# A macaron block on eight cores: the query left at its own length, its length put into the output norm's eps, and a new order of all engines

## The chip, the cores and the metric

One Trainium2 chip, eight cores, each running the same program on its own batch row. The metric is the device time of the slowest core in microseconds (us), lower is better.

## The reference, cut to what matters

The input is 8 rows of 256 tokens with 256 features. Each row goes through half a feed-forward net (layer norm, Hadamard transform, gated product of width 1024, Hadamard transform, product back), an attention block, and the same net again. The attention block has 16 heads of 128 features; each token has one query, four keys and four values a head:

```python
q = short_conv(h @ Wq.T, conv_q)            # four taps, then silu
k = short_conv(h @ Wk.T, conv_k); v = short_conv(h @ Wv.T, conv_v)
q = q / max(norm(q), 1e-12); k = k / max(norm(k), 1e-12)
log_alpha = -exp(A_log) * softplus(g_raw + dt_bias)     # a decay for every feature
# in chunks: u solves a triangular system; o = SCALE * (q*exp(G) @ S + attn @ u); S is carried on
rstd = rsqrt(mean(o * o) + 1e-5)
o = o * rstd * onorm_w * sigmoid(gate)
out = o @ Wo.T
```

The output o is linear in q. So with q left unnormalised, at length n, o is n times too large, and rsqrt(mean(o * o) + 1e-5 * n * n) gives the same product o * rstd.

## The kernel before, in words

**Tiling.** The heads are taken in eight pairs (s = 0 to 7). Features stand on the 128 partitions; the free axis holds two heads of 256 tokens, 512 columns. The 256 tokens of a head are cut into 8 chunks of 32 tokens with four keys each, so a pair has 16 blocks u of 128 rows (token and key). The blocks u = 8*hb + c belong to half hb (head) and chunk c.

**A pair's work, by name of its functions.** TensorE (PE) projects (project_k for the four keys and, as b = 4, the query; project_v; decay; gate). ScalarE (ACT) takes the last tap (tap_k, tap_v), VectorE (DVE) adds the other three (conv_k, conv_v, three steps m of two halves each), ACT applies silu into KQ (silu_k) or V (silu_v). DVE sums the decay (softplus, add_up) and forms distances (distance), ACT their exponentials (factors). GpSimd (POOL) and DVE multiply keys and query by these factors (level, levels), PE multiplies the blocks (products, four quarters q of five levels l), DVE and ACT copy the results (evacuate, keep). From them the inverses are built (rows or row, unfold, join, turn, place, first, second, third, fourth). The recurrence then runs over the chunks, for both halves: rhs on PE, rhs on DVE (tile Rs), solve on PE, solve on ACT (Us), update on PE, update on DVE (S). read_out forms the output of two chunks in PSUM; out_square, out_root and out_scale on ACT normalise it into ot; turn_out and output on PE, gated and output on DVE add it to the stream x1.

**The query's norm.** square (ACT, line 1571) squares the query's 512 columns into sq. total (PE, line 870) multiplies sq by a matrix of ones, so that every partition of a bank gets the sum over the 128 features, [128, 512]. clamp (DVE, 2189) takes the maximum with 1e-24 into rn. root (ACT, 1578, two steps) makes it to the power -1/2 by Ln and Exp. scale (DVE, 2196) multiplies the query in KQ by it and raises the semaphore v_kq. distance with l = 2, query and levels on DVE and level on POOL wait for v_kq. In the output norm, out_root (1764) adds 1e-5 as the bias of its Ln; ss holds the mean squares of four blocks of 128 tokens, one column each.

**Order.** Each engine runs a hand-laid list of calls: some 40 to 140 calls ahead of the rounds, a loop over p = 2 to 7 whose body handles parts of the pairs p, p - 1, p - 2 and p - 3, and a list behind it for the last pairs (last = 7) and the second feed-forward net (net.*). PE's loop starts at line 1118, DVE's at 2520. Two PSUM banks (0 and 1) are shared by the projections, norm sums, transposes, gates and outputs in the order of a table, bank_uses (line 536), and three accumulators by acc_uses (573); who takes a bank waits for who had it before. ACT changes between two function tables (Silu, and Ln with Exp) by loads written into its list: 12 ahead of the rounds, 6 in the body, 6 behind. Weights are loaded by SyncE in a fixed order as the projections free them.

## Time and profile before

| | us |
|---|---|
| runs | 697.82, 703.13, 737.12 (median 703.13) |
| the profiled execution, its own time | 691.86 |
| its span, first to last instruction, slowest core | 690.1 |
| spans of the eight cores | 675.3 to 690.1 |

The profile shows the slowest core, core 1. PE is TensorE's matmuls, PEld its weight loads, DVE VectorE, ACT ScalarE, POOL GpSimd. Busy times of one engine count overlapping instructions once. A product of fp32 operands appears as two records of a matmul and two of a load. "issue" is time in which an engine waited for nothing that the profile shows. Line 791 is the helper that issues nearly all products, 2132, 2135, 1474 and 1475 those of DVE and ACT, so that tiles tell what an instruction is.

### The profile page before, as it was taken

The numbers are of one execution on the slowest core, as the hardware profiler recorded it, in microseconds if no ns is written. First come the engines' busy times: TensorE is split into PE (matmuls) and PEld (weight loads), VectorE is DVE, ScalarE is ACT, GpSimd is POOL, SyncE is SP. The second block draws the span as 40 slices with busy tenths as digits, with TensorE's granted clock in tenths as the row PEclk, the third lists the DMA queues.
The fourth block names the chain that finished last, engine by engine and source line by source line (L and its number), as shares of the span: only waits on it lengthen the run. The fifth ranks groups of instructions, "written<-read, shape, count | busy, mean of one in ns | idle before, by whom it ended". The sixth has DMA issues, their size and how long they took to land.

```text
span 690.1 us, 24769 instructions; the slowest of 8 cores (675.3 to 690.1 us)
## 1 busy us (share of the span) xinstructions
PE 613.1 (89%) x10522; PEld 499.0 (72%) x10522; DVE 514.3 (75%) x1258; ACT 467.5 (68%) x1092; POOL 260.2 (38%) x442
## 2 busy tenths in 40 slices
PE   8986886779999899989997999899989979889998
PEld 7774764567877687767776877687767767678777
DVE  3649889986789669977997899689978767731342
ACT  3248767876768768778877878688877566634362
POOL 2020362753464325634543554255443805220000
PEclk9998787877889879999999999899999989965799
DMA  8711031130101301130112001300020000400000
GB/s 239 231 38 62 31 85 40 32 86 26 33 17 41 86 18 33 40 88 9 42 40 88 23 27 40 88 3 1 2 88 3 2 3 3 139 3 1 1 1 16
DMA packets 17678, 31.97 MB, mean 46 GB/s; under 512 B 1952, under 2 KB 6816, under 8 KB 17440
## 3 DMA queue, kind: packets, MB, share of 16 engines
q1 hardware_dynamic: 17568, 30.39, 14.7%
q8 instruction: 83, 1.36, 0.8%
q14 instruction: 27, 0.22, 0.1%
HBM read 30.12 MB, written 0.26 MB: 44 GB/s over the span
## 4 chain that ended last, share of the span: by engine, by line
PE 65%; ACT 17%; DVE 9%; issue 6%; POOL 2%; DVEq 0%; POOLq 0%; ACTq 0%
PE bank L791 55%; PE bank L210 4%; DVE acc L2135 3%; PE bank L667 3%; PE bank L883 2%; ACT acc L1474 1%; DVE Rs L2135 1%; ACT Ztc L1474 1%; ACT Ztf L1474 1%; PE bank L892 1%; ACT kdT L1474 1%; ACT Us L1474 1%; ACT L1909 1%; ACT rn L1475 1%; POOL kexp L2855 1%
## 5 line engine op out<-in xcount | busy, mean ns | idle before, releaser
L2135 DVE SCALAR_TENSOR_TENSOR acc<-bank,vc,acc 128x255 f32<-128x255 f32 (+2 forms) x432 | 179.9, 474 | 16.1 <-ACT acc L1474 15.9
L2132 DVE TENSOR_TENSOR X<-KQ,Fl 128x640 f32<-128x640 f32 x128 | 105.7, 849 | 2.2 <-PE bank L791 1.9
L791 PE MATMUL bank<-X 128*32 128x20 f32 (+3 forms) x4096 | 87.4, 214 | 18.0 <-issue 15.3
L791 PEld LDWEIGHTS bank<-X 128*32 128x32 f32 x4096 | 71.5, 120 | 36.9 <-issue 26.2
L2855 POOL TENSOR_TENSOR kdec<-KQ,Fe 128x256 f32<-128x256 f32 x64 | 54.3, 868 | 106.4 <-PE bank L892 97.3
L791 PE MATMUL bank<-xT,WK 128*128 128x256 f32 x320 | 83.9, 410 | 9.2 <-ACT kdT L1474 3.3
L1474 ACT ACTIVATE acc<-bank,vc 128x256 f32<-128x256 f32 x144 | 60.6, 475 | 43.4 <-PE bank L791 42.7
L791 PEld LDWEIGHTS bank<-xT,WK 128*128 128x128 f32 x320 | 62.5, 206 | 21.0 <-issue 11.8
L791 PE MATMUL bank<-xT,WV 128*128 128x256 f32 x256 | 71.1, 427 | 6.7 <-DVE acc L2135 2.2
L2885 POOL COPY X<-KQ 128x640 f32<-128x640 f32 x32 | 27.4, 855 | 129.4 <-PE bank L791 75.1
L1474 ACT ACTIVATE Us<-bank 128x128 f32<-128x128 f32 x128 | 35.0, 275 | 56.5 <-PE bank L791 55.7
L791 PEld LDWEIGHTS bank<-xT,WV 128*128 128x128 f32 x256 | 52.5, 216 | 16.2 <-issue 8.7
L2135 DVE SCALAR_TENSOR_TENSOR Rs<-V,knT,bank 128x128 f32<-128x128 f32 x112 | 38.2, 343 | 29.3 <-PE bank L791 28.8
L2855 POOL TENSOR_TENSOR kexp<-KQ,Fe 128x256 f32<-128x256 f32 x64 | 48.2, 778 | 22.5 <-PE bank L791 22.5
L791 PE MATMUL bank<-Us,kdT 128*128 128x128 f32 x224 | 50.7, 315 | 5.1 <-ACT Us L1474 2.8
L791 PE MATMUL bank<-Rs,Ztf 128*128 128x128 f32 x224 | 49.7, 309 | 5.7 <-DVE Rs L2135 5.6
L791 PE MATMUL bank<-S,kexp 128*128 128x128 f32 x224 | 52.4, 321 | 2.0 <-DVE S L2135 1.0
L791 PEld LDWEIGHTS bank<-Us,kdT 128*128 128x128 f32 x224 | 37.6, 204 | 13.9 <-ACT Us L1474 10.8
L2911 POOL TENSOR_TENSOR LZ<-LZ,LT 128x15 f32<-128x15 f32 (+7 forms) x105 | 43.3, 412 | 8.2
L2135 DVE SCALAR_TENSOR_TENSOR S<-S,egl,bank 128x128 f32<-128x128 f32 x96 | 32.8, 344 | 17.6 <-PE bank L791 16.3
L791 PEld LDWEIGHTS bank<-Rs,Ztf 128*128 128x128 f32 x224 | 36.2, 200 | 13.3 <-DVE Rs L2135 10.5
L791 PEld LDWEIGHTS bank<-Zc,E 32*32 32x32 f32 (+1 forms) x1792 | 37.7, 114 | 11.1 <-ACT Ztf L1474 4.6
(209 smaller groups left out, 1247.9 us busy)
## 6 DMA issues: line engine op xcount, KB each, us to landing
WK<-in_wk SPq DMA_DIRECT2D x40, 256.0 KB, 2.6
WV<-in_wv SPq DMA_DIRECT2D x32, 256.0 KB, 4.1
wu<-in_wu SPq DMA_DIRECT2D x8, 512.0 KB, 6.6
WO<-in_wo SPq DMA_DIRECT2D x8, 256.0 KB, 3.5
wdh<-in_wd SPq DMA_DIRECT2D x1, 1024.0 KB, 11.6
WF<-in_wf SPq DMA_DIRECT2D x8, 128.0 KB, 2.6
WG<-in_wg SPq DMA_DIRECT2D x8, 128.0 KB, 3.7
cs<-in_cst SPq DMA_DIRECT2D x1, 536.5 KB, 14.8
```

Source lines behind the costliest of these rows:

```text
L210: return e.matmul(o, l, r, start=start, stop=stop, skip_group_check=True)
L667: return e.matmul(o, l, r, start=start, stop=stop, skip_group_check=True)
L791: return e.matmul(o, l, r, start=start, stop=stop, skip_group_check=True)
L883: ins = e.transpose(o[:, P * c:P * c + P], V[:, s % 2, 4 * q + c, :], ident)
L892: ins = e.transpose(o[:, P * c:P * c + P], kdec[:, c, :], ident)
L1474: return e.activation(o, i, f, scale=scale)
L1475: return e.activation(o, i, f, bias=bias, scale=scale)
L2132: return e.tensor_tensor(o, a, b, op)
L2135: return e.scalar_tensor_tensor(out=o, in0=a, scalar=sc, in1=b, op0=op0, op1=op1)
L2855: return e.tensor_tensor(o.rearrange("p u (g i t) -> p (u g) i t", g=4, i=R), kq[:, g0:g0 + 8, 0:R, :], f.unsqueeze(2).broadcast_to([P, 8, ...
L2885: e.tensor_copy(X0[:, :, 0:40], kk.rearrange("p g i t -> p g (i t)")).then_inc(g_copy, 1)
L2911: e.tensor_tensor(LZ[:, j + 1:16, 0:cc], LZ[:, j + 1:16, 0:cc], tmp, SUB).then_inc(g_row, 1)
```

## The change

The sums of squares go to four columns of a bank in place of 512: 16 products, each with 32 tokens of sq as the stationary block and one column of ones. Product u writes 32 output rows and one column, so that the sums stand as the output's rows do: tokens on partitions, one column for each of the four blocks that ss has. clamp makes of them the eps, max(sum, 1e-24) * 1e-5 * 128, into the new tile qe. The functions root and scale go, with their semaphores. add_eps (DVE) adds qe to ss between out_square and out_root, and out_root has no bias any more. What waited for v_kq waits for the silus of all five (a_k), distance with l = 2 for nothing. The lists of PE, ACT, DVE and POOL, bank_uses and acc_uses are laid anew. Table loads: 10 ahead of the rounds, 6 in the body, 8 behind.

```diff
+        qe = sb("qe", [P, 4, 4])
...
-                mm(o[:, :], ones, sq[:, :]).then_inc(p_norm, 1)
+                for u in range(16):
+                    g, n = (u % 8 + 2 * (u // 8)) % 4, 2 * (u % 8 // 4) + u // 8
+                    ins = mm(o[half(g), n:n + 1], sq[:, 32 * u:32 * u + 32], ones[:, 0:1])
+                ins.then_inc(p_norm, 1)
...
-            def root(s, k):
...
-                    w.wait_ge(a_osq, nth(s, 1, j or 0))
-                    act(rs[:, n], ss[:, n], ACT.Ln, bias=eps_c, scale=1.0 / P).then_inc(a_ms, 1)
+                    w.wait_ge(v_ss, nth(s, 1, j or 0))
+                    act(rs[:, n], ss[:, n], ACT.Ln, scale=1.0 / P).then_inc(a_ms, 1)
...
             def clamp(s):
...
-                w.wait_ge(v_sp, every(s, 1))
-                e.tensor_scalar(rn[:, 0, :], bank[bank_use["norm", 0, s][0]][:, :], 1e-24, None, MAX).then_inc(v_max, 1)
-
-            def scale(s):
...
-                tt(c, c, rn[:, 0, :].rearrange("p (g t) -> p g t", t=8), MUL).then_inc(v_kq, 1)
+                e.tensor_scalar(qe[:, s % 4, :], bank[bank_use["norm", 0, s][0]][:, 0:4], 1e-24, 1e-5 * P, MAX,
+                                MUL).then_inc(v_max, 1)
+
+            def add_eps(s, j=None):
...
+                w.wait_ge(v_max, every(s, 1))
+                w.wait_ge(a_osq, nth(s, 1, j or 0))
+                n = slice(0, 4) if j is None else slice(2 * j, 2 * j + 2)
+                tt(ss[:, n], ss[:, n], qe[:, s % 4, n], ADD).then_inc(v_ss, 1)
...
-                elif l == 2:
-                    w.wait_ge(v_kq, every(s, 1))
-                else:
+                elif l > 2:
                     w.wait_ge(a_F, nth(s, 12, 3 + 2 * (l - 3) + 1))
...
-                w.wait_ge(v_kq, every(s, 1))
+                w.wait_ge(a_k, every(s, 5))
```

The parts of the loop bodies that the prediction speaks of, one call after another. PE from the products of the second quarter on:

```
before: products(p-1,1,4) turn_out(p-3) project_v(p-1,2) gate(p-1) join(p-2,0) output(p-3) join(p-2,1)
        products(p-1,2,0..2) project_v(p-1,3) products(p-1,2,3..4) first(p-2,0) ... third(p-2,0) total(p)
        turn_v(p-2,2) ... products(p-1,3,3) solve(p-2,0,0) products(p-1,3,4)
after:  products(p-1,1,4) gate(p-1) turn_out(p-3) join(p-2,0) output(p-3) join(p-2,1) project_v(p-1,2)
        products(p-1,2,0..1) project_v(p-1,3) first(p-2,0) ... products(p-1,3,2) third(p-2,1)
        products(p-1,3,3) total(p) products(p-1,3,4) fourth(p-2,1) update(p-2,0,0)
```

PE in the recurrence: before `solve(p-3,0,5) products(p-1,0,2) update(p-3,0,5) solve(p-3,1,5)`, after `solve(p-3,0,5) solve(p-3,1,5) products(p-1,0,2) products(p-1,0,3) update(p-3,0,5) update(p-3,1,5)`. ACT: after, `tap_k(p,4) out_square(p-3) keep(p-1,0) spread(p-2,0) out_root(p-3,0)`. DVE: after, `evacuate(p-1,0,3) conv_k(p,4,2) add_eps(p-3) levels(p-1,1,4)`, and at the end of the body `evacuate(p-1,3,0) evacuate(p-1,3,1) clamp(p)`; before, the clamp stood between evacuate(p-1,2,2) and evacuate(p-1,2,3). ACT ahead of the rounds, after: `silu_k(0,4)`, the load of the Ln and Exp table, `factors(0,0)`, `factors(0,1)`, `square(0)`; before, the silu was followed by silu_v(0,0), square(0), tap_k(1,0), silu_v(0,1), the load, factors(0,1) and the two steps of root.

## Rows read from the trace of the kernel before

**Rows 1.** The page: busy share by engine, instruction queue, chain's shares by engine.
```profile
PE 613.1 (89%) x10522; PEld 499.0 (72%) x10522; DVE 514.3 (75%) x1258; ACT 467.5 (68%) x1092; POOL 260.2 (38%) x442
...
q8 instruction: 83, 1.36, 0.8%
...
PE 65%; ACT 17%; DVE 9%; issue 6%; POOL 2%; DVEq 0%; POOLq 0%; ACTq 0%
```

**Rows 2.** Busy time by stretch: stretch, length, engines' busy us (instructions), granted clock, DMA.
```profile
40.00:120.00 80.00, 63.09 (x708) 47.71 (x707) 66.05 (x149) 57.89 (x109) 24.59 (x33) 0.80 0.19 56
120.00:550.00 430.00, 387.77 (x7669) 316.68 (x7668) 360.80 (x870) 329.06 (x769) 210.39 (x378) 0.92 0.13 38
550.00:690.00 140.00, 125.44 (x1962) 103.65 (x1960) 67.69 (x202) 69.44 (x192) 20.84 (x24) 0.84 0.06 21
345.00:414.00 69.00, 62.07 (x1276) 51.29 (x1277) 60.81 (x148) 54.94 (x131) 33.67 (x60) 1.00 0.15 45
...
610.00:620.00 10.00, 9.29 (x122) 7.26 (x121) 2.74 (x8) 4.86 (x11) 0.00 (x0) 0.50 0.01 2
```

**Rows 3.** The chain in order of time: start, us, what; the round's load.
```profile
362.76 1.28 ACT L1909
...
430.18 1.28 ACT L1909
...
499.12 1.28 ACT L1909
```

**Rows 4.** Waits between 120 and 550 us: total, times, longest.
```profile
PE bank L791 <- issue: 14.7, 14, 2.2
...
DVE rn L2194 <- PE bank L791: 9.3, 6, 2.1
```

**Rows 5.** Instructions by shape: busy us of all, mean ns of one, idle before.
```profile
L791 PEld LDWEIGHTS bank<-X 128*32 128x32 f32 x4096 | 71.5, 120 | 36.9 <-issue 26.2 <-DVE Pd L2253 3.6 <-DVE X L2132 1.5
...
L791 PE MATMUL bank<-X 128*32 128x20 f32 x2048 | 29.5, 195 | 0.8 <-issue 0.8
...
L791 PE MATMUL bank<-sq,cs 128*128 128x512 f32 x16 | 11.9, 836 | 2.9 <-ACT sq L1475 1.3 <-DVE acc L2135 0.9
L1475 ACT ACTIVATE rn<-rn,cs 128x512 f32<-128x512 f32 x16 | 11.6, 725 | 0.2
...
L1475 ACT ACTIVATE rn<-rn 128x512 f32<-128x512 f32 x16 | 10.1, 629 | 3.1 <-DVE rn L2194 3.0
```

**Rows 6.** PE in order of time, one round: start, us, instruction, count, idle before.
```profile
371.15 1.16 PE L791 MATMUL bank<-X 128*32 128x60 f32 x92 [2.21 <-issue]
...
380.46 1.12 PE L791 MATMUL bank<-sq,cs 128*128 128x512 f32 x2
...
384.79 0.45 PE L791 MATMUL bank<-X 128*32 128x20 f32 x32
```

**Rows 7.** DVE in order of time, the same round.
```profile
381.62 0.69 DVE L2194 TENSOR_SCALAR rn<-bank 128x512 f32<-128x512 f32 x1 [1.14 <-PE bank L791]
382.23 0.23 DVE L2253 COPY_PREDICATED Pd<-cs,bank 128x80 f32<-128x80 uint32 x1
...
392.72 0.69 DVE L2132 TENSOR_TENSOR KQ<-KQ,rn 128x512 f32<-128x512 f32 x1
393.32 0.17 DVE L2309 TENSOR_SCALAR Cn<-LA 128x16 f32<-128x16 f32 x1
393.44 0.69 DVE L2132 TENSOR_TENSOR rn<-C 128x512 f32<-128x512 f32 x1
```

**Rows 8.** ACT in order of time: the fifth tap and the last square's sum.
```profile
356.16 0.82 ACT L1474 ACTIVATE acc<-bank,vc 128x256 f32<-128x256 f32 x2
...
357.79 0.24 ACT L1761 ACTIVATION_READ_ACCUMULATOR ot<-bank 128x1 f32 x1
```

**Rows 9.** The start in order of time: the first query's silu on ACT.
```profile
63.72 0.63 ACT L1475 ACTIVATE KQ<-acc 128x512 f32<-128x512 f32 x1
```

**Rows 10.** The start in order of time: POOL's first copy of keys and query.
```profile
71.10 1.24 POOL L2885 COPY X<-KQ 128x640 f32<-128x640 f32 x1 [26.71 <-DVE KQ L2132]
```

More of the change, by code:

```diff
@@ L1464, in delta_tensor @@
             net.down(0, 7)
+            net.gate_up(1, 7)
             net.down(1, 4)
@@ L2048, in delta_scalar @@
             shift(last)
+            keep(last, 3)
+            place(last, 0)
             solve(last - 1, 0, 5)
-            place(last, 0)
+            solve(last - 1, 1, 5)
             place(last, 1)
```

1139 lines of the change are left out of this document (559 added, 580 removed), and 50 rows, old and new, of the table OUT_BANK.

## The prediction

> **What bounds the kernel now.** I read the page's first part, then the stretches (busy time by stage), the chain of work that ended last, the waits, the instructions by shape and last the order of time of single rounds. Over the span PE is busy 89%, DVE 75%, ACT 68% and POOL 38% [rows 1]. That average hides the stages. Between 120 and 550 us, where three head pairs are in flight at once, PE is busy 387.8 of 430 us, DVE 360.8 and ACT 329.1, at a mean granted clock of 0.92; after 550 us DVE and ACT fall to half, and PE alone stays near 90% [rows 2]. The table load of line 1909 stands once in each round of the order and marks its length: 362.76, 430.18 and 499.12 us, so 67.4 and 68.9 us a round [rows 3]. In one round at full clock (345 to 414 us) PE works 62.1 of 69.0 us, DVE 60.8 and ACT 54.9 [rows 2]. So PE is the first bound and DVE stands just behind it; ACT has slack, but it stands inside the recurrence (solve, update), whose steps PE waits for. In the waits of the 430 us the biggest idle time of PE goes to "issue", 14.7 us, in which nothing that the profile shows was awaited [rows 4].
>
> **What goes.** Per head pair, of which there are eight:
> - PE: the product of all ones with the squares, two records of 128x512, 11.9 us for eight, so 1.49 us each [rows 5]; at full clock 1.12 us [rows 6].
> - DVE: the clamp on 512 columns and the multiplication of the query, 0.69 us each as durations, but each holds the queue for about 0.6 us: the clamp begins at 381.62 and what follows at 382.23, the multiplication at 392.72 and the next at 393.32 [rows 7]. Together 1.21 us.
> - ACT: Ln and Exp over 512 columns, 0.63 and 0.72 us [rows 5], 1.35 us together. They share their rows with the decay's, which stay; so 8 of the 16 go.
> - Waits: in six of the eight pairs DVE stands before the clamp until PE has done the sums, 9.3 us in all [rows 4], 1.14 us in the round I follow [rows 7]. Now the sums stand ahead of the last product of the fourth quarter, and the clamp behind a copy that needs that product, so this wait goes.
>
> **What comes.**
> - PE: 16 products with a stationary block of 32 columns and one moving column; I expect two records each as everywhere here, 32 in all. The nearest shape in the trace, 128x20 with the same block, has 2048 records in 29.5 us busy, which is 64 groups of 32 at 0.46 us [rows 5], and 0.45 us in the round [rows 6]. The 16 go round the four strips of 32 output rows as those do. I take 0.46: PE gains 1.49 - 0.46 = 1.03 us a pair. The other end: every weight load alone, 32 times the 120 ns of the row of loads [rows 5], 3.84 us, which would be a loss of 2.35 us. I take the lower one since the shape, strips and loads are the same.
> - The Trainium skill, "TensorE: Matmul & The Clock Gate", section "Wait — 56ns, not 53.3ns?", says that matmuls never start less than about 25 ns apart however narrow they are; by that rule 32 records would need 0.8 us (an estimate from the page), 0.34 more than the row, and eight pairs would give back 2.7 us of the sum. The trace disagrees for this shape: 14 ns a record in groups that use the four strips [rows 5].
> - DVE: the clamp on four columns and the addition add_eps, nearest a 128x16 operation of 0.17 us that holds the queue 0.12 us [rows 7]. Two of them 0.3 us. DVE gains 1.21 - 0.3 = 0.9 us a pair, and up to 1.14 us of wait.
> - A new wait: add_eps waits for the squares of the output norm on ACT. On ACT these stand right behind the tap of the fifth projection. Four squares with their sums ended 1.05 us after that tap did (356.98 to 358.03) [rows 8]; on DVE one pair of tap additions (0.87 us) stands between. So DVE may stand 0.2 to 0.4 us, and behind it are the level 4 factors of the second quarter and then the products that read them. Bounds: 0 if ACT is early, 1.05 us if it is late by all its squares; I take 0.2. ACT's own Ln waits for add_eps, with the evacuation and one copy between: nothing.
> - Table loads: 12 ahead of the rounds, 6 in each and 6 behind before; 10, 6 and 8 after. The count stays 54 at 1.28 us [rows 3]. Nothing.
> - eps without a bias, four columns in ss, the wait for a_k in place of v_kq: nothing beyond the above.
>
> **The order.** All five queues get new lists (SP's alone stays, its transfers being triggered by the same counts of projections). I can't price each swap. Bounds: PE idles 42.2 us in the 430 [rows 2]; no order gives more than that back, and a poor order could lose as much again. In the round I see two movements with a reason. The third value projection moves from ahead of the joins to between the second join and the products of the third quarter, where PE stood 2.21 us with nothing to wait for [rows 6]; and several solves of the two halves now stand side by side, so that each half's copy on ACT has the other's product as cover. I take zero for the order as such in the main case, and a third of the idle for a rival.
>
> **The sum**, against the profiled execution's own 691.86 us (span 690.1 and 1.8 us around it):
> - Six rounds: each gives between PE's 1.03 and DVE's 0.9 + 1.14 - 0.2 = 1.8 us. Both engines are near 90%, so neither value alone can hold. I take 1.3: 7.8 us.
> - The start: POOL waits 26.7 us for the first query and begins its copies at 71.10, the silu of that query began at 63.72 and ended at 64.35 [rows 9, 10]. Without the norm there stand between them a table load (1.28) [rows 3] and the factors, one Exp of 512 columns and two smaller ones, which I put at two rows of 0.63 [rows 5], and the handing over: about 67.5, 3.6 us earlier. Until 120 us DVE is busy 66 of 80 us [rows 2], so its own work doesn't eat this. I take 3.5 (bounds 0 and 5). This covers the first two pairs, whose savings fall there.
> - The end: the last pair has no norm left to save in the end stretch, and add_eps stands on the path twice: +0.3 us (bounds -3 and +3 for the order).
> - -7.8 - 3.5 + 0.3 = -11.0 us: 680.9 us, 1.6% less. The shown runs are 697.82, 703.13 and 737.12 (median 703.13); of the profiled one and the lower two the middle is 697.82, 0.9% above the profiled. So I carry the ratio over: 697.82 x 0.984 = 686.8, which I give as 687.
>
> **Rivals** (on the profiled execution's scale, in brackets on that of 697.82).
> - PE alone decides (B). For it: the chain of work that ended last is 65% PE [rows 1]. Then only 6 x 1.03 us count, the earlier start is eaten by PE's order, +0.3: 686.0 (691.9). Against it: PE's idle times are set by DVE and ACT too.
> - The order closes idle time (C). For it: 42.2 us of it, a third in one "issue" stall a round that a moved projection could cover. 6.2 us of work, 14.0 us of idle, 3.5 at the start, -0.3: 23.4 us less, 668.5 (674.2). Against it: the list of before was packed the same way by the look of the dense stretch from 390 to 414.
> - Slower: PE's stream of instructions runs dry (D). In each round PE stands with all inputs ready after the joins' two bursts of 128 records, 2.21 us in the one I follow [rows 6]. The page counts 83 packets of instructions with 1.36 MB [rows 1]. The 16 products turn 4 records into 64 and stand among products of the same kind, between the two last of the fourth quarter. If this makes a second stall of 2.21 us in seven pairs, 15.5 us come on top: 696.4 (702.4), slower than before. It decides from 11.0/7 = 1.6 us a pair. Against it: 60 more in a round of some 2600 is 2%, and long projections stand close by. The Trainium skill, "Runtime: NRT & Kernel Launch", section "Instruction fetch mechanics", says instructions come in blocks of 256 and that crossing a block is mostly hidden; by it the stall would be nearly nothing and D out, but this trace has its 2.21 us, so D keeps a chance.
> - The change doesn't do what it says (E): the 16 loads go one by one at 120 ns, so 3.84 us stand in place of 0.46: 8 x 3.38 = 27 us more, 707.9 (714). Against it: the row of 128x20.
>
> Not a case of its own: in the end stretch the granted clock is 0.50, the lower of its two levels, all through 610 to 620 us, where PE is busy 9.29 of 10 us with the recurrence's small products [rows 2]. An order that keeps PE fuller there could remove some of it, and one with more holes could lengthen it. It belongs to C and to the edges of the range.
>
> **How the numbers follow.** A 0.42, B 0.23, C 0.20, D 0.12, E 0.03. This kernel's measurement can tell about 2% from no change; that is 678.0 and 705.7 on the profiled scale. Faster by over 2%: nearly all of C (0.19), a third of A (0.14; its own range is 674 to 687) and 0.02 of B: 0.35. Slower by over 2%: E and a quarter of D, whose stall may be longer than one: 0.07. Between: 0.58. The range reaches from a little under C to a little over D on the scale of 697.82: 672 to 704.
>
> **What would show it.** Right: a table load that marks the rounds every 66.2 us in place of 67.4 at full clock; the 32 records of the sums within 0.5 us; no wait of DVE at the clamp; POOL's first copy near 67.5; add_eps waiting less than 0.4 us. B: rounds of 66.4 with DVE's idle time grown by what it saved. C: PE over 92% in the rounds, the stall after the joins gone. D: "issue" at line 791 up by 1.6 us or more a round near the sums. Wrong altogether: a longer round, above all a solve or update that waits over 1 us for ACT behind a table load.

## The result, and the profile after

The changed kernel took 664.58 us (median of 664.92, 659.26, 667.33 and 664.23), the kernel before beside it 700.48 us (697.82, 703.13, 737.12 and 697.49). The ratio is 0.948, with a 95% interval of 0.936 to 0.960: faster. The forecast of 687 us and its range from 672 us both lie above that.

The page of the changed kernel, its engines, its instruction queue and its chain, against [rows 1]:

```profile
PE 591.7 (89%) x10762; PEld 490.2 (74%) x10762; DVE 508.5 (77%) x1259; ACT 457.2 (69%) x1076; POOL 258.9 (39%) x442
...
q8 instruction: 85, 1.39, 0.9%
...
PE 62%; DVE 18%; ACT 12%; issue 6%; POOL 0%; DVEq 0%; ACTq 0%
```

PE lost 21 us of busy time, DVE 6 and ACT 10. The eight wide products were 11.9 us of PE's part [rows 5], and the narrow ones took 4.2 us in their place. The slowest core of before stood at half clock for 92 us, that of after for 65, so a part of the rest is the same work at a higher granted clock.

Stretches of its slowest core (busy us by engine and instructions, granted clock, DMA), to be held against [rows 2]:

```profile
40.00:120.00 80.00, 58.37 (x768) 45.68 (x766) 63.73 (x145) 54.61 (x104) 25.38 (x34) 0.85 0.20 56
120.00:530.00 410.00, 374.06 (x7836) 311.24 (x7836) 358.34 (x875) 324.07 (x762) 210.13 (x378) 0.94 0.14 40
530.00:663.00 133.00, 121.79 (x1975) 101.47 (x1973) 66.61 (x199) 67.41 (x191) 18.88 (x22) 0.83 0.07 22
369.00:432.00 63.00, 59.28 (x1313) 49.73 (x1309) 58.40 (x144) 52.99 (x128) 34.94 (x59) 1.00 0.17 49
603.00:619.00 16.00, 15.10 (x172) 12.52 (x176) 3.21 (x11) 8.31 (x32) 0.00 (x0) 0.71 0.00 1
```

The dense part is 20 us shorter and its clock stands at 0.94 in place of 0.92. PE idles 35.9 of 410 us, before 42.2 of 430: a little less, no more. In a round at full clock PE now works 59.3 of 63 us. And in the end stretch, where the clock was 0.50 throughout, it is 0.71 here.

One table load of each round, on ACT in order of time (start, us):

```profile
276.74 1.28 ACT L1912 ACT_TABLE_LOAD   x1
...
341.88 1.28 ACT L1912 ACT_TABLE_LOAD   x1
...
409.38 1.28 ACT L1912 ACT_TABLE_LOAD   x1
...
476.76 1.28 ACT L1912 ACT_TABLE_LOAD   x1
```

Rounds of 65.1, 67.5 and 67.4 us on this core, against 67.4 and 68.9 [rows 3]. The first is one without half clock; in the second, PE stood 2.3 us behind the first join (the longest "issue" below) and then ran at half clock; in the third the granted clock was 0.81 from 439 us on.

Waits from 120 to 530 us (total, times, longest), against [rows 4], and the new work by shape (busy us of all, mean ns of one), against [rows 5]:

```profile
PE bank L793 <- issue: 13.9, 15, 2.3
...
DVE ss L2128 <- ACT ot L1752: 0.2, 1, 0.2
```

```profile
L793 PE MATMUL bank<-cs,sq 128*32 128x1 f32 x256 | 4.2, 176 | 0.7 <-ACT kdT L1476 0.7
...
L2190 DVE TENSOR_SCALAR qe<-bank 128x4 f32<-128x4 f32 x8 | 1.4, 177 | 0.8 <-PE bank L793 0.8
...
L2128 DVE TENSOR_TENSOR ss<-ss,qe 128x4 f32<-128x4 f32 x7 | 1.3, 191 | 1.0 <-ACT ot L1752 1.0
```

"Issue" is nearly what it was (14.7 before), DVE's wait at the clamp is gone from the rounds, and the addition waited once, 0.2 us. The sums of a pair take 4.2/8 = 0.53 us of PE. The two small DVE operations take 0.18 and 0.19 us each.

Where the time went is best read from milestones. For every kernel below I took, from its one profiled execution, the starts of named calls on each of the eight cores, and the time that the clock records show at half clock between them. "Start" ends at the last solve of the first half of pair 0, "five rounds" at that of pair 5, "last pairs" at that of pair 7. All are means over the cores, in us, the half clock in brackets; the 28 to 30 us behind them hardly change. The medians take in every execution; in some, whatever the kernel, the cores of one die or of both show a granted clock of 0.81 for 100 us or more and run longer, and the intervals given further down leave the slower of these out.

| kernel | median, (before beside it) | start | five rounds | last pairs | mean span |
|---|---|---|---|---|---|
| before | 700.5 | 207.2 (19) | 340.1 (19) | 107.5 (46) | 683.3 |
| after | 664.6 (700.5) | 201.3 (27) | 330.9 (15) | 94.6 (22) | 655.8 |
| old_order_new_work | 750.9 (709.4) | 214.1 (40) | 374.1 (88) | 110.7 (50) | 727.5 |
| load_moved | 742.9 (709.4) | 215.5 (41) | 378.0 (89) | 110.8 (50) | 732.9 |
| norm_off_path | 747.2 (709.4) | 218.5 (44) | 371.2 (61) | 111.2 (52) | 729.6 |
| new_order_old_work | 679.6 (709.4) | 212.1 (21) | 332.4 (3) | 91.5 (18) | 665.0 |
| eps_early | 732.1 (701.6) | 212.6 (37) | 363.1 (67) | 110.3 (48) | 714.5 |
| wait_filled | 739.5 (701.6) | 217.8 (46) | 367.3 (68) | 110.0 (50) | 723.7 |
| scale_late | 716.4 (701.6) | 209.0 (19) | 355.1 (35) | 107.5 (45) | 700.0 |
| turn_first | 679.0 (701.6) | 205.9 (17) | 329.4 (9) | 94.7 (23) | 658.9 |
| before_narrow | 741.2 (702.7) | 220.8 (44) | 364.1 (61) | 106.9 (44) | 720.3 |
| sums_and_wide | 735.6 (702.7) | 216.0 (30) | 360.8 (40) | 109.2 (46) | 714.6 |
| before_new_tail | 696.7 (702.7) | 213.7 (24) | 342.4 (20) | 91.7 (19) | 676.6 |
| after_and_wide | 670.9 (702.7) | 211.0 (17) | 329.7 (5) | 88.6 (11) | 658.2 |
| before_both | 730.6 (700.0) | 218.3 (29) | 360.6 (32) | 106.6 (44) | 715.0 |
| before_narrow_covered | 756.6 (700.0) | 220.9 (47) | 390.1 (101) | 105.7 (41) | 745.3 |
| after_uncovered | 692.3 (700.0) | 208.7 (18) | 338.3 (28) | 92.0 (16) | 668.0 |
| after_total_back | 680.6 (700.0) | 208.2 (18) | 331.5 (12) | 93.1 (18) | 661.8 |
| before_shift | 704.3 (705.0) | 212.5 (26) | 342.0 (23) | 108.1 (47) | 690.9 |
| after_shift | 670.6 (705.0) | 208.6 (22) | 330.7 (17) | 93.1 (18) | 661.4 |

So the 27.5 us between the mean spans are 5.9 in the start, 9.2 in five rounds and 12.9 in the last pairs, less 0.5 behind them. A linear fit through the 160 core spans of the table, with a constant for each kernel, gives 0.39 us for each us at half clock and 0.08 us for each us at 0.81 (an estimate; it leaves 2.3 us of scatter). The 0.81 falls mostly into the start. There it stood for 71 us in the mean of before (four cores for 128 to 149 us, four for none) and on no core of after, whose 37 us of it lie later; in the kernels measured after these two it stood there for 86 to 152 us. So 5.9 us is too much for the start: the four cores of before without it reached the milestone at 203.3 us, after's eight at 201.3, which leaves 2.0. Rounds and last pairs compare better than starts and whole spans.

### The profile page after: what moved, and what is told of

The parts are those of the page before. It is cut to its first block, busy times and chain, and to the rows that moved or that the text cites. A ratio compares the mean times of both kernels' runs of the same rounds, so it can differ in the third digit from the quotient of the medians.

```text
span 662.8 us, 25236 instructions; the slowest of 8 cores (646.9 to 662.8 us)
## 1 busy us (share of the span) xinstructions
PE 591.7 (89%) x10762; PEld 490.2 (74%) x10762; DVE 508.5 (77%) x1259; ACT 457.2 (69%) x1076; POOL 258.9 (39%) x442
## 4 chain that ended last, share of the span: by engine, by line
PE 62%; DVE 18%; ACT 12%; issue 6%; POOL 0%; DVEq 0%; ACTq 0%
PE bank L793 50%; DVE acc L2131 9%; PE bank L210 4%; PE bank L669 3%; PE bank L888 3%; DVE Rs L2131 2%; DVE X L2128 2%; ACT acc L1476 2%; PE bank L897 2%; ACT Ztf L1476 1%; DVE S L2131 1%; ACT Us L1476 1%; PE bank L1060 1%; ACT V L1476 1%; ACT ot L1752 1%
## 5 line engine op out<-in xcount | busy, mean ns | idle before, releaser
L2128 DVE TENSOR_TENSOR X<-KQ,Fl 128x640 f32<-128x640 f32 x128 | 106.6, 843 | 4.5 <-PE bank L793 4.5
L793 PE MATMUL bank<-X 128*32 128x20 f32 (+3 forms) x4096 | 84.3, 212 | 13.9 <-issue 10.3
L793 PE MATMUL bank<-xT,WK 128*128 128x256 f32 x320 | 81.1, 400 | 15.5 <-DVE acc L2131 12.2
L793 PEld LDWEIGHTS bank<-X 128*32 128x32 f32 x4096 | 70.0, 117 | 30.0 <-issue 20.9
L2854 POOL TENSOR_TENSOR kdec<-KQ,Fe 128x256 f32<-128x256 f32 x64 | 58.5, 935 | 75.1 <-PE bank L897 72.3
L2884 POOL COPY X<-KQ 128x640 f32<-128x640 f32 x32 | 23.9, 747 | 125.0 <-PE bank L793 97.3
L793 PEld LDWEIGHTS bank<-xT,WV 128*128 128x128 f32 x256 | 51.8, 213 | 12.9 <-issue 5.4
L2907 POOL TENSOR_TENSOR LT<-LA,LZ 128x15 f32<-128x15 f32 (+7 forms) x105 | 39.3, 374 | 45.7 <-issue 34.4
L2854 POOL TENSOR_TENSOR kexp<-KQ,Fe 128x256 f32<-128x256 f32 x64 | 50.6, 815 | 15.9 <-ACT Fe L1477 15.9
L793 PE MATMUL bank<-Rs,Ztf 128*128 128x128 f32 x224 | 48.0, 310 | 5.5 <-DVE Rs L2131 5.2
L793 PE MATMUL bank<-S,kexp 128*128 128x128 f32 x224 | 49.5, 316 | 2.3 <-DVE S L2131 1.0
L793 PE MATMUL bank<-Zc,E 32*32 32x16 f32 (+2 forms) x1792 | 41.0, 192 | 3.5 <-ACT Ztf L1476 1.3
```

The lines of the kernel that those rows point to most:

```text
L793: return e.matmul(o, l, r, start=start, stop=stop, skip_group_check=True)
L2128: return e.tensor_tensor(o, a, b, op)
L2854: return e.tensor_tensor(o.rearrange("p u (g i t) -> p (u g) i t", g=4, i=R), kq[:, g0:g0 + 8, 0:R, :], f.unsqueeze(2).broadcast_to([P, 8, ...
L2884: e.tensor_copy(X0[:, :, 0:40], kk.rearrange("p g i t -> p g (i t)")).then_inc(g_copy, 1)
L2907: e.tensor_tensor(tmp, LA[:, j + 1:16, 8 * (j % R) + j // R].unsqueeze(2).broadcast_to([P, rr, cc]), LZ[:, j, 0:cc].unsqueeze(1).broadcast ...
```

## The experiments

Theory O: the order made most of the gain. Rival W: the removed work made it. Rival K: the clock of the last pairs. The first four kernels set the two halves of the change against each other.

**The new work in the old order.** The functions of after, the call lists of before:

```
 # ScalarE:  - root(s, 0), root(s, 1)
 # VectorE:  - scale(s)
 #           + add_eps(s), one to three calls ahead of gated(s)
```

> The work of the change alone (16 one-column products, no root, no scale, small clamp, eps added on VectorE) in the order of before on all four engines; the call lists of before are kept but for root and scale, and the sums are added to the squared lengths one to three calls ahead of the gate. Theory O (the order made most of the gain; what left the stage in which the inverses are built counts, what left the recurrence doesn't): 6 to 12 us below before, 685 to 692, and the time from the last solve of one pair to the first of the next stays above 32 us (before 33 to 35, after 28.5 to 32.7). Rival W (the removed work made it; the order only fits it): 25 us or more below before, 675 or less. Rival K (the tail's 37.5 us at half clock made a good part): 6 to 12 us below unless the half-clock stretch is gone as well.

Measured: 751 us beside 709 us, 41 us slower than before by the medians and 43 by the fastest execution of each (740.06 and 696.59), on neither side of what O and W allowed. Three stretches of core 5, with the granted clock in the third column from the right:

```profile
282.00:292.00 10.00, 8.38 (x304) 6.88 (x299) 8.55 (x20) 8.62 (x20) 4.34 (x7) 1.00 0.05 14
292.00:306.00 14.00, 10.01 (x223) 8.11 (x224) 7.24 (x20) 7.17 (x15) 4.00 (x6) 0.76 0.31 98
306.00:323.00 17.00, 16.74 (x315) 14.26 (x313) 9.59 (x19) 10.20 (x24) 5.70 (x7) 0.57 0.01 3
```

Up to 292 us it is like before. Then the clock falls, and from 306 to 323 PE is busy 16.7 of 17 us at little more than half clock. That happened in every round (88 us at half clock in five rounds, 19 before). What follows: the work that went was worth less than nothing where it stood, and a saving of PE time can be paid back several times by the clock.

**The table load, then the norm's steps off the path of the inverses.**

```
 # ScalarE: LOAD(Ln/Exp): third(p-2, 0) | here      ->  here | factors(p, 0)
 # norm_off_path also: square(p) behind fourth(p-2, 0);
 #   total(p) on TensorE behind products(p-1, 3, 3), clamp(p) behind evacuate(p-1, 3, 1)
```

> As the one before it, and ScalarE's load of the Ln/Exp table, which before stood between the third and the fourth step of the inverses, stands ahead of the first factors of the pair instead (six places). Theory O: each of the six rounds gives back about the load's 1.28 us and what queued behind it, 6 to 9 us in all below the old order with the new work. Rival W and rival K: no difference beyond 2 us.

> As the one before it, and also the square of the query (ScalarE, 0.9 us, before between second and third step of the inverses), the sums on TensorE (between third and fourth) and the clamp stand where the changed kernel has them: behind the fourth step and behind the product (3,3). Theory O: another 5 to 9 us (0.9 us of the square and 0.5 us of the sums in six rounds), so that about 12 to 18 us below the old order with the new work. Rival: 0 to 2 us, since PE has other work waiting at each of these places.

Measured: 743 (ratio 1.060, 1.049 to 1.072) and 747 us (1.067, 1.057 to 1.078). The median of load_moved is 8 us below 751, as theory O had it, but its mean span is 5 us longer and its five rounds 4 us. Theory O's reason for the gain, that these steps stood on the path, falls: first to fourth step took 6.0 us in both of the first two kernels, and in norm_off_path, where they took 5.2, the whole was no faster. But one thing moved with the sums. In the first two kernels most of the half clock of a round began about 17 us behind its first join, just behind the sums; in norm_off_path, where the sums stood later, it began about 23 us behind it.

**The old work in the new order.**

```
-                for u in range(16): ... one-column products ...
+                mm(o[:, :], ones, sq[:, :]).then_inc(p_norm, 1)
 # VectorE: + a clamp of 512 columns, + scale(s) into sq;  ScalarE: + Ln, Exp on sq
```

> The complement: the order of after on all engines, but with the amount of work of before. TensorE sums by one 128x128 by 512 product (the eps then gets the sums of other elements), VectorE clamps 512 columns as well and multiplies 512 columns (into a tile nobody reads), ScalarE takes Ln and Exp of 512 columns of that tile; these stand off the path of the inverses, ahead of the factors (s,1) and (s,2), and nobody waits for them. Theory O: 8 to 14 us above after, 672 to 680, so that 20 us or more of the gain stay. Rival W: within 10 us of before, 690 or more.

Measured: 679.6 us, ratio 0.961 (0.945 to 0.976). The new order keeps most of the gain with all the old work in it: rival W falls. From 203 to 540 us on core 3, first this kernel, then before (each in its own fence):

```profile
203.00:540.00 337.00, 310.82 (x6510) 253.86 (x6510) 301.71 (x744) 269.02 (x646) 171.58 (x311) 1.00 0.13 39
```

```profile
203.00:540.00 337.00, 303.71 (x6330) 249.54 (x6329) 290.38 (x699) 263.08 (x632) 164.58 (x287) 0.97 0.14 39
```

In the same 337 us PE did 180 more instructions, and its clock never left full speed. Taken over the rounds without any half clock, a round lasts 67.3 us before (14 of 40 rounds), 66.1 here (35 of 40) and 64.8 in after (23 of 40). That isn't quite like with like: 13 of the 14 are from the first four rounds, and the fifth is the shortest of before. A line fitted through the five rounds of all 160 cores, with a constant for each kernel, leaves 332.7 us without half clock for before, 331.3 here and 325.1 for after (an estimate). So once the clock is out of it the work is worth 1.2 to 1.3 us a round, and the order something between 0.3 and 1.2 us.

**Is it the wait ahead of the joins?** In the old order with the new work TensorE waited up to 1.2 us for the gated output, five times, since add_eps stands in between (the waits of PE, total, times, longest):

```profile
PE bank L791 <- issue: 17.7, 13, 3.4
PE bank L1058 <- ACT ot L1922: 4.9, 5, 1.2
```

Theory G said that this wait tips the clock. Four kernels, each with one edit:

```
 eps_early:   add_eps(s) ahead of conv_k(s+3, 4, 2), not behind it
 wait_filled: + for _ in range(5): mm(b[:, 0:P], ident, ones)    # ahead of the wait in turn_out
 scale_late:  (before) out_scale(s) behind spread(s+1, 0), spread(s+1, 1), not ahead
 turn_first:  (after)  turn_out(s) ahead of gate(s+2), not behind
```

> The old order with the new work again, but for pairs 0 to 4 VectorE adds the sums to the squared lengths one convolution step earlier (0.9 us), so that the output root ends about 0.9 us earlier and TensorE's turn of the gated output waits some 0.2 to 0.5 us more than in before, where the first such kernel waited 1.1 us more. Theory G (the first one lost its time because this extra wait stands ahead of TensorE's stall behind the joins, and the granted clock fell to 0.5 for 7 to 21 us in each round behind it): if the wait is what tips the clock, the half-clock stretches inside the rounds go, and with theory O the time is 685 to 695. Rival N (the new narrow products or something else in the new work takes the clock down): stays at 735 to 750.

> The old order with the new work as first run (742 to 751), and TensorE makes five 128x128 products of the constant tiles, about 1.1 us that nobody reads, ahead of its wait for the gated output of pairs 0 to 4. The data path waits exactly as long as it did. Theory G: the granted clock stays up in most rounds and the time falls by 20 us or more, although TensorE has more to do. Rival N or a rival by which the wait itself costs the time: no change or up to 5 us more.

> The kernel before with all its old work, and one move: ScalarE's output scale of pairs 0 to 4 stands behind the two spreads of the next pair instead of ahead of them, so that the gated output is some 1.2 to 1.5 us later and TensorE waits for it ahead of the joins. Theory G: the clock falls inside the rounds here too, 30 to 45 us above before, about 735. Rival (a wait of 1.5 us costs 1.5 us): five such waits, at most 8 us above before.

> The kernel after, and one move in TensorE's list alone: the turn of the gated output stands ahead of the gate projection of pair s+2 (1.03 us) instead of behind it, for pairs 0 to 4, so that TensorE has nothing to do while the squared lengths go over VectorE and ScalarE (about 1.0 us). Theory G: the clock falls inside the rounds as it did in the old order with the new work, 20 us or more above after. Rival (only the wait counts): 1.0 us in five rounds, 3 to 6 us above after.

Measured: 732 (1.044, 1.036 to 1.052), 740, 716 (1.026, 1.018 to 1.034) and 679 us (0.961, 0.955 to 0.967). Neither a shorter nor a filled wait brought the clock back (67 and 68 us at half clock in the rounds). A longer one does cost more than itself: 2.1 us more idle time ahead of turn_out, in each of five rounds, made 15 us in scale_late's rounds, with 35 us at half clock. In turn_first the wait grew by 1.0 us a round (PE's idle time directly ahead of turn_out 0.0 to 1.03 us) and the rounds did not get longer. So G is at most a small part, and the new order bears such a wait where the old one doesn't.

**The narrow products alone.**

```
 # before, in total(s):
-                mm(o[:, :], ones, sq[:, :]).then_inc(p_norm, 1)
+                for u in range(16): ... one-column products, as in after ...
 # clamp(s) reads sq in place of the bank
 # sums_and_wide: eps_early, + mm(o[:, :], ones, sq[:, :]) ahead of the 16
```

> The kernel before in its own order with all its work on VectorE and ScalarE, but TensorE makes the sums by 16 one-column products (0.45 us) instead of one 512-column product (1.12 us). The clamp then reads the 512 squares themselves, not their sums, so the query is scaled by other numbers; its cost is that of before. Theory A (activity: the wide product is what kept TensorE's granted clock up between the third and the fourth step of the inverses; the falls of the first four kernels in the old order begin about 17 us behind the first join, where the sums stand, and where the sums stood later they began 23 us behind it): half-clock stretches of 7 to 10 us per round at that place, 20 to 40 us above before, 720 to 740. Rival P (less work is less time): 0.67 us in each of six rounds below before, 694 to 700.

> The old order with the new work and the sums added early (732), and TensorE makes the 512-column product as well, ahead of the 16 one-column ones and into the same bank, which they overwrite: 1.12 us more work in each round. Theory A: the falls at 17 us behind the first join go, and the time falls by 20 us or more, to 692 to 710. Rival P: 5 to 9 us more, 737 to 742.

Measured: 741 us beside 703 us for before_narrow. Replacing 1.12 us of TensorE's work by 0.43 us made the kernel slower by 38 us by the medians and by 34 by the fastest execution of each (728.64 and 694.74); 10 of the 37 us between the mean spans go with its longer time at 0.81 (196 us against 71, at 0.08). Rival P falls, and theory A's first part is shown. One round on PE (start, us, instruction, count, idle before), and its stretches:

```profile
308.85 1.33 PE L789 MATMUL bank<-Tz,Ztc 32*32 32x16 f32 x128
310.11 0.40 PE L789 MATMUL bank<-X 128*32 128x60 f32 x13
314.50 1.35 PE L789 MATMUL bank<-X 128*32 128x60 f32 x83 [3.99 <-issue]
...
324.53 0.43 PE L789 MATMUL bank<-cs,sq 128*32 128x1 f32 x32
```

```profile
305.00:311.00 6.00, 4.99 (x279) 4.08 (x277) 5.38 (x9) 4.66 (x12) 1.82 (x2) 1.00 0.10 16
311.00:319.00 8.00, 4.50 (x95) 3.66 (x97) 3.01 (x9) 2.83 (x5) 2.80 (x4) 0.79 0.37 126
319.00:323.00 4.00, 3.44 (x120) 2.77 (x120) 3.00 (x9) 3.15 (x8) 0.20 (x1) 1.00 0.36 102
323.00:343.00 20.00, 19.61 (x328) 16.90 (x329) 11.48 (x23) 13.77 (x31) 6.31 (x8) 0.55 0.01 3
```

There are two falls. The first lies behind a stall of 3.99 us with nothing to wait for; before had 2.21 us in the round of [rows 6], and over five rounds and eight cores the longest stall behind the joins is 1.8 us in before and 2.5 here. The second begins at 323 us, where the sums stand. Summed over rounds 1 to 5, the half clock that began within 9 us of the first join was 8 us in before and 16 in before_narrow, and what began later 11 and 45 us.

sums_and_wide came out at 736 us by the median (eps_early 732), near what rival P said, but its fastest execution is the faster of the two (720.77 against 726.00). The equal mean spans (714.6 and 714.5) hide a difference too: its cores stood at 0.81 for 170 us, those of eps_early for 89, which is 7 us by the fitted 0.08. The clock tells more than the time. On cores 0 to 3, none of which stood at 0.81 in the rounds of either profiled execution, the five rounds went from 362.2 to 356.7 us although each had 1.12 us more work, and in all cores the later half clock went from 50 to 19 us. So the wide product does hold the clock at its place, and gives back about twice its price there; the early fall stayed (17 and 21 us). The fall of 20 us in the whole, which theory A had forecast, did not come.

**The tail alone.** before with the order of after from the first solve of pair 5 on, on all four engines:

```
 # each engine: calls of before up to ("solve", 5, 0, 0), then the rest in the order of after
 # root(7, 1) and scale(7) at the head of the new part; no add_eps
```

> The kernel before with all its old work, in its own order up to the first solve of pair 5, and from there on all four engines in the order of after. Before and after differ by 13 us (mean of the eight cores) behind the last solve of pair 5, of which 24 us less at half clock. Theory T (that is the order of the tail, whatever the work): 10 to 14 us below before, 687 to 691, with 20 us or less at half clock behind that point instead of 46. Rival: the tail's clock hangs on the work removed or on what the rounds ahead leave: within 4 us of before.

Measured: 697 us beside 703 us, with a wide spread (689 to 727), so the time alone says little. In the profiled execution the last pairs took 91.7 us against 107.5 in before and 94.6 in after, with 19 us at half clock against 46; theory T's mechanism is shown, and its 10 to 14 us are there in the part that was edited (15.8, less 2.3 that the five rounds lost). Core 5 of before and then of this kernel, over 30 us that begin 57 and 52 us ahead of the last solve:

```profile
590.00:600.00 10.00, 7.67 (x220) 6.16 (x210) 3.65 (x9) 4.84 (x10) 3.31 (x4) 0.65 0.01 3
600.00:610.00 10.00, 10.00 (x126) 8.44 (x121) 2.22 (x7) 3.14 (x8) 0.00 (x0) 0.50 0.01 2
610.00:620.00 10.00, 9.56 (x133) 7.82 (x131) 0.74 (x3) 4.20 (x12) 0.00 (x0) 0.50 0.01 2
```

```profile
598.00:608.00 10.00, 8.36 (x293) 7.11 (x292) 6.49 (x25) 4.09 (x10) 5.46 (x6) 0.98 0.13 52
608.00:618.00 10.00, 9.27 (x158) 7.53 (x157) 3.67 (x10) 6.88 (x16) 0.61 (x1) 0.85 0.01 4
618.00:628.00 10.00, 9.02 (x166) 7.15 (x163) 1.35 (x5) 7.20 (x23) 0.00 (x0) 1.00 0.01 2
```

In before all eight cores ran 37 or 38 us in one piece at half clock here. PE was busy 10.00 of 10 us in one of these stretches, with small products, and the clock stood at 0.50 all the same.

**The wide product in the new order.**

```
+                mm(o[:, :], ones, sq[:, :])
                 for u in range(16): ... one-column products ...
```

> The kernel after, and TensorE makes the 512-column product ahead of the 16 one-column ones, 1.12 us more work in each round. In the new order the rounds hold only about 3 us at half clock, so theory A gives back less than half of it: 0 to 6 us above after, 664 to 671, with the half clock in the rounds down from 14 us to 5 or less. Rival P: 7 us or more above after. Rival (the clock pays for it): below after.

Measured: 671 us (0.959, 0.949 to 0.968), mean span 658.2 against 655.8. The half clock fell from 15 to 5 us in the rounds and from 22 to 11 behind them, and that pays for about all of the 1.12 us a pair. It may pay for more: behind the start, cores of after_and_wide took 447.3 us in the mean, those of after 454.4 and those of after_shift, a run below, 452.9. What is lost is in the start, where its cores stood at 0.81 for 145 us and those of after for none. By the medians nothing in this study beat after.

**More instructions, and cover.** The next four were to tell how the narrow products act, and what in the new order protects it.

```
 before_both:           total(s): the 16 one-column products, then the wide one over them
 before_narrow_covered: products(s+1,2,2..4) behind second, turn and third, in place of ahead of first
 after_uncovered:       the same move backwards, in after
 after_total_back:      square, total and clamp of pairs 2 to 7 where before has them, in after
```

> The kernel before as it is, in which TensorE makes the 16 one-column products ahead of the 512-column one, into the same bank, which the wide one then overwrites: only 32 instructions and 0.45 us more in each round, no work removed, nothing later. With the narrow products alone in place of the wide one the half clock over rounds 1 to 5 rose from 8 to 16 us within 9 us of the first join and from 11 to 45 us later (mean of the cores). Theory A (the wide product's columns keep the clock up between the steps of the inverses): later half clock stays below 20 us. Theory S (32 more instructions shift TensorE's instruction stream, and the stall behind the joins grows): the early half clock rises to 15 us or more even though nothing was removed. If both hold, 705 to 718; if S alone made it all, 730 to 745; if A alone, 700 to 708.

> The kernel before with the narrow products in place of the wide one (741; its query is scaled by other numbers), and one more move in TensorE's list: the products (s+1,2,2), (2,3) and (2,4) of rounds 1 to 5 stand between the steps of the inverses, as in the kernel after, instead of ahead of the first step. Theory A with cover (what the new order changes is that TensorE always has products beside the steps, and its idle 0.95 us between first and fourth step goes): the later half clock falls from 45 to below 20 us, and the time by 15 us or more, to 700 to 725. Rival (another part of the new order does it): within 5 us of 741.

> The kernel after, and the same move backwards: the products (s+1,2,2), (2,3) and (2,4) of rounds 1 to 5 stand ahead of the first step of the inverses again. TensorE then idles about 0.9 us between first and fourth step. Theory A with cover: later half clock of 10 us or more in the rounds, where after has none, and 8 to 25 us above after. Rival (only the idle time counts): 0.9 us in five rounds, 3 to 6 us above after, and no later half clock.

> The kernel after, and the sums of pairs 2 to 7 stand where before has them: the square on ScalarE behind the second step of the inverses, the 16 one-column products on TensorE behind the third, the clamp on VectorE ahead of the evacuations. The next transposes of V wait for the clamp, as their bank is the same. Theory O (what leaves the stage of the inverses counts): 0.6 us of the square and 0.5 us of the sums come back on the path in six rounds, 5 to 9 us above after. Rival: the place of the sums makes no difference where the steps are covered, 0 to 3 us above after. No later half clock by either.

before_both: 731 us beside 700, above the 705 to 718 forecast if both theories held; by the fastest execution of each the difference is 34 us (725.57 and 691.70). It removes nothing and adds 0.45 us and 32 records of TensorE a pair. Cores 0 to 3 (in this execution cores 4 to 7 stood at 0.81 for over 100 us more); their spans in before are 684.2, 690.1, 681.4 and 679.1 us, and their five rounds, free of 0.81 in both, went from 339.9 to 354.5 us:

```profile
core 0: 706.9 us, clock 0.888
core 1: 702.9 us, clock 0.891
core 2: 704.6 us, clock 0.892
core 3: 709.1 us, clock 0.878
```

Both theories hold in part. The later half clock stayed at 12 us, since the wide product is there (A), and the early one rose from 8 to 20 us (S). Rounds without any half clock were longer too, 71.4 us (7 of 40; 69.7 in the four of them without 0.81) against 67.3. The stalls without a wait had moved, on all eight cores alike: from the products (4,2,0) to the projection (4,3), from (5,2,0) to (5,2,2), where they are 2.9 us in place of 1.8. Why is seen further down.

before_narrow_covered: 757 us, 1.085 (1.073 to 1.097), the opposite of what was forecast. It didn't test cover, because the move made a new wait. VectorE evacuates a quarter only when all five of its products are done; it now stood until then, its clamp came late, and TensorE's next transposes waited for the clamp (PE's waits on core 5, total, times, longest):

```profile
PE bank L884 <- DVE acc L3025: 17.8, 9, 3.5
```

In before_narrow the same row has 3.1 us, and 0.9 as the longest. The kernel after moves VectorE's evacuations back with the products. One engine's list can't be moved alone.

after_uncovered: 692 us beside 700, mean span 668.0. The later half clock in the rounds went from 0 to 17 us and the rounds from 330.9 to 338.3 us, while rounds without half clock stayed at 65.0 us, although PE idled 0.87 us more between the first and the fourth step. This is cover at work: products between the steps are worth 7 us in five rounds; the idle time makes up to 4 of them, and the 13 us more at half clock up to 5 by the fitted 0.39. The clock's part is the less certain one, as after_shift and after_total_back, which keep the cover, also have 11 and 9 us of later half clock. after_total_back: 681 us with a very wide spread (664 to 713; ratio 0.961, 0.940 to 0.982); its rounds are those of after (331.5 against 330.9), although first to fourth step took 6.4 us in place of 5.6. The place of the sums makes no difference in the new order. (Its clamp stands ahead of the evacuations of the third quarter, a little earlier than in before.)

**The place in the instruction stream.**

```
 # total(s), in before and in after:
+                if s == 0:
+                    for u in range(64):
+                        mm(o[half(u % 4), 0:1], sq[:, 32 * (u % 16):32 * (u % 16) + 32], ones[:, 0:1])
```

> The kernel before with 64 one-column products (128 instructions of TensorE, about 0.9 us) added once, at the sums of pair 0; their bank is overwritten by the wide product. All rounds are as they were. Theory S (TensorE's stall behind the joins hangs on where its stream of instructions stands): the stalls without a wait of 1.7 to 1.9 us that all eight cores have in the products (2,2,0), (4,2,0) and (5,2,0) of before move to other places or change their length in all cores alike, the half clock of the rounds changes with them, and the time moves by 5 us or more, either way, for 0.9 us of work. Rival (a stall belongs to its burst of small products): the same places and lengths, 1 us above before.

> The same 64 products added once in the kernel after. Theory S: the stalls of 1.8 to 2.3 us in the first join of pairs 3 and 4 and the 7.7 and 5.1 us at half clock behind them move or go; the time moves by less than in the old order, 3 us or less either way, since the new order has no half clock later than 9 us behind the join in any round. Rival: no change of place, 1 us above after.

Measured: 704 us beside 705 (1.005, 0.997 to 1.012), and 671 us (0.955, 0.927 to 0.983). In before_shift the stalls are where they were on all eight cores, in the products (1,2,0) to (6,2,0): by the expectation theory S falls. In after_shift the stall in the first join of pair 3 stayed as well (2.6 us, before 2.3), that of pair 4 was gone on most cores, and the rounds are as long as in after. But I had chosen the step badly. The page counts 83 packets of 16 KB for PE's 10522 records, 127 records a packet [rows 1], and 85 for 10762 in after; 64 products are 128 records, about one whole packet, so they shift the stream against its packets by nothing. And the moves in before_both fit packets of 128: the sums of 2, 5 and 6 pairs ahead of these places had put in 64, 160 and 192 records, and the stalls stand 64 (pair 1, from (1,2,0) to (1,2,2)), 96 and 64 records later, which is what those lack to the next multiple of 128. That was worked out behind the last run, and no run tested it by an expectation of its own.

The traces of all twenty kernels bear it out, however. Count PE's records from the first, and take from record 1300 on the stalls of over 1 us without a wait that five or more cores share. There are 164, at only 44 record numbers (1476, 1604, 2741, 2869, 4007, 4135 and so on), and all lie within 5 records of a comb with a step of 126.6, in old and new order, whatever call stands there. The 10522 records of before over its 83 packets are 126.8. And the packets tell the rest: over all 1413 stalls of over 1 us from there on, on however many cores, the last packet of PE's instruction queue had landed 1.26 to 1.58 us ahead of the stall's end (5th and 95th percentile, median 1.42); at the edges without a stall, in before, after and before_both, that time is scattered from 0.5 to 13 us. So TensorE stands at the edge of a packet when a packet comes late, and goes on 1.4 us behind its landing. So theory S holds, and it is the place of the edges that before_both moved. How long a stall gets is another matter. In before those in (2,2,0) to (6,2,0) take 1.5 to 2.0 us, with the 16 DMA engines 0.7 to 0.8 busy with other transfers meanwhile; but that in (1,2,0) takes 1.9 us, and one among the last pairs 2.5, with nothing beside them, and no run moved a transfer.

## Why the prediction was wrong, step by step

- **What goes and comes:** right in size. The sums take 0.53 us (forecast 0.46), the clamp's wait went, the addition waited 0.2 us in all. The six rounds were forecast to give 1.3 us each from the work, and the work gives 1.2 to 1.3 us a round in the new order. The mean round of after is 66.2 us, the very figure that the prediction names, but that is luck: it was meant for rounds at full clock, which take 64.8. By the Trainium skill, "TensorE: Matmul & The Clock Gate", section "Wait — 56ns, not 53.3ns?", 32 records would need 0.8 us (estimate from the page); the rows have 0.53, and 0.43 in the timeline of before_narrow, so the measurement decides against that floor here.
- **"I take zero for the order as such": this step failed.** The order is worth 0.3 to 1.2 us a round without half clock, and more through the clock: new_order_old_work, with the order alone, is 30 us faster than before by the medians (679.6 and 709.4) and 18 by the mean spans. It is even what makes the removal of work a gain at all: the same work in the old order is 41 us slower than before. The forecast treated the two as a sum; they are not one.
- **The start:** 3.5 forecast, 5.9 measured, of which 2.0 are left against the cores of before that never stood at 0.81. So the term was not too small, and it came about otherwise: POOL's first copy came at 62.59, not near 67.5, 8.5 us earlier than before, as the order of the start was tightened as well, and most of that was lost again before the last solve of pair 0.
- **"The end ... +0.3 us (bounds -3 and +3 for the order)": the largest miss.** This term is the step that put the time outside the range. It gave 12.9 us. I had read 0.50 in [rows 2] and put it aside as "Not a case of its own". 24 us less at half clock are about 9 of the 12.9 by the fitted 0.39, and before_new_tail shows that the order alone brings them (107.5 to 91.7 us, 46 to 19 us at half clock).
- **B** (PE alone): no, the rounds are shorter than its 66.4. **C** was nearest, and right about an order that keeps PE fuller in the end stretch, but not by its own road: PE's idle share went from 9.8% to 8.8% only, and the stall after the joins is still there (2.3 us on the slowest core). The "issue" time that it wanted closed was also not one stall a round but 14 in six rounds [rows 4]. **D** is wrong for after ("issue" 14.7 to 13.9 us), yet its mechanism is real: with the narrow products in the old order the longest stall behind the joins grew from 1.8 to 2.5 us in the mean. The Trainium skill, "Runtime: NRT & Kernel Launch", section "Instruction fetch mechanics", has blocks of 256 instructions whose crossing is mostly hidden. The rows agree with the block: 127 records, each with its weight load, are 254 instructions. They disagree with the rest behind bursts of small products, where crossing one cost 1.5 to 4 us. **E** is out.
- The sum: 11.0 forecast against 27.5 of the mean spans: 1.3 x 5 = 6.5 against 9.2 in five rounds, 3.5 against 5.9 at the start, and about 1 (with the sixth round) against 12.9 behind. About 2.7 of the 27.5 go with the 34 us less at 0.81 (at 0.08), which the change has no part in as far as the runs show.

What stays open: how much of the remaining loss in the old order, beyond the two falls, is the instruction stream, and why crossing a packet's edge costs less in the new order. The join stretch there has the projections behind both joins, and this may be what its fetches need; no run changed that alone. The falls are tied to the edits that move them; why the clock falls at just these places is not shown.

## What to carry to other kernels

Before an edit that makes TensorE's work smaller, look at the granted clock on either side of it: where wide products alternate with bursts of small ones, the wide one may be what holds the clock, and taking it out can cost tens of microseconds. A new order must be priced through the clock as well as through waits, above all in a stretch that stands at half clock with PE "busy". Where TensorE stands without a wait at the same record on all cores, look for the edge of an instruction packet there. And lists of several engines are one edit: test them together, since half of one can be slower than none.

## What the runs showed of the hardware

- 0.69 us less TensorE work a pair, at one place, made 38 us more (before_narrow, medians). 0.45 us more, at the same place, made 31 us more (before_both). The clock and the stream of instructions make small edits act far off.
- Half clock can stand beside a full engine: PE busy 10.00 of 10 us at 0.50, on small products (before, core 5).
- A us at half clock cost 0.39 us in this kernel (fit over 160 core spans), where time spent wholly on TensorE's clock would cost 0.5. A us at 0.81 cost 0.08 us.
- Sixteen 32-column loads with one moving column take 0.43 to 0.53 us, 13 to 17 ns a record over four strips.
- TensorE's stalls of over 1 us without a wait stand at the same record on all eight cores, 126.6 records apart or a multiple of it in all twenty kernels, and end 1.4 us (median of 1413) behind the landing of an instruction packet. Adding 64 to 192 records ahead moves them to other calls, adding 128 does not.
